# Graph attention edge stage: unrolled groups, one wide VectorE weighting, a PSUM histogram and sixteen row buffers

## What was changed

The edge stage is written out straight, without engine loops, so that addresses are constants and gathers read src_i and dst_i themselves. Feature rows get sixteen buffers, table rows four groups' worth. VectorE scales all twelve heads of a row in one operation; ScalarE instead copies the twelve weights into columns 768 to 779 beside the scaled row, and TensorE sums features and weights in two products instead of three. The histogram accumulates in its PSUM bank over all groups, and the addition on VectorE goes. Flags are spread to twelve heads once for all tiles. The table gathers of group 0 no longer wait for the stores of node_rows.

```diff
+    XR = 4 * EG
+    VW = D + H
...
-        XR = 2 * EG
...
-        vv = scratch("vv", [P, EG, D])
+        vv = scratch("vv", [P, EG, VW])
...
-                base = lap * XR + gb * EG
-                g.tensor_copy(ix_s[:, gb, :], src_i[:, bass.ds(base, EG)]).then_inc(e_ix, 1)
-                g.tensor_copy(ix_d[:, gb, :], dst_i[:, bass.ds(base, EG)]).then_inc(e_ix, 1)
...
+            for n in range(GROUPS):
+                if n >= 4:
+                    g.wait_ge(e_sc, n - 3)
...
+                        out=tg_d[:, n % 4, j, :], out_offset=None, in_=node_table[:, :],
+                        in_offset=bass.IndirectOffsetOnAxis(ap=dst_i[:, t:t + 1], axis=0))\
+                        .then_inc(e_tab[n % 4], 16)
+                if n == 0:
+                    for i in range(NU):
+                        g.wait_ge(a_st[i], 16 * ring_uses(NT, NU, i))
...
-                        g.wait_ge(e_vv, (lap - 1) * XR + slot + 1)
-                        g.wait_ge(e_va, (lap - 1) * XR + slot + 1)
+                    t = n * EG + j
+                    if t >= XR:
+                        g.wait_ge(e_vv, t - XR + 1)
...
+                        out=xg[:, t % XR, :], out_offset=None, in_=node_rows[:, :],
+                        in_offset=bass.IndirectOffsetOnAxis(ap=src_i[:, t:t + 1], axis=0))\
+                        .then_inc(e_x[n % 4], 16)
...
-                mm(bank(2 * b + 1, D - 512), same[:, j, :], vv[:, j, 512:D], start=True, stop=True)
-                mm(bank(2 * b + 1, H, D - 512), same[:, j, :], eem[:, gb, 0, j, :], start=True, stop=True)\
-                    .then_inc(e_mm, 1)
+                mm(bank(2 * b + 1, VW - 512), same[:, j, :], vv[:, j, 512:VW], start=True, stop=True).then_inc(e_mm, 1)
...
-                    for h in range(HV, H):
-                        at = h // 2 * FC + h % 2 * DH
-                        last = nc.scalar.activation(vv[:, j, h * DH:(h + 1) * DH], xg[:, gb * EG + j, at:at + DH],
-                                                    ACT.Copy, scale=eem[:, gb, 0, j, h:h + 1])
+                copy(vv[:, t % EG, D:VW], eem[:, t // EG % 2, 0, t % EG, :]).then_inc(e_va, 1)
...
-                v.tensor_copy(dsc[:, gb, :], dst_f[:, bass.ds(t0, EG)])
-                v.tensor_copy(fb[:, :, :], flag_t[:, bass.ds(t0, EG)].unsqueeze(2).broadcast_to([P, EG, H]))\
-                    .then_inc(e_fb, 1)
...
-                v.tensor_tensor(deg[:, :], deg[:, :], ps[0:ET, 6 * 512:6 * 512 + P], ALU.add).then_inc(e_deg, 1)
...
+                v.tensor_tensor(
+                    vv[:, j, 0:D].rearrange("p (c i d) -> p c i d", i=2, d=DH),
+                    xg[:, t % XR, :].rearrange("p (c f) -> p c f", f=FC)[:, :, 0:2 * DH]
+                    .rearrange("p c (i d) -> p c i d", i=2),
+                    eem[:, n % 2, 0, j, :].rearrange("p (c i) -> p c i", i=2).unsqueeze(3)
+                    .broadcast_to([P, C, 2, DH]), ALU.mult).then_inc(e_vv, 1)
```

More of the change, by code:

```diff
@@ L194, in build @@
         ph = ExitStack()
-        XR = 2 * EG
         dst_row = scratch("dst_row", [P, 2, EG * P], I32)
[L197 to L200, removed]
+        tg_d = scratch("tg_d", [P, 4, EG, TAB])
         sc = scratch("sc", [P, EG, H])
         lk = scratch("lk", [P, EG, H])
-        fb = scratch("fb", [P, EG, H])
+        flagx = scratch("flagx", [P, ET, H])
         flagT = scratch("flagT", [EG * H, P + 1])
@@ L309, in build @@
         e_row = [sem(f"e_row_{i}") for i in range(2)]
-        e_tab = [sem(f"e_tab_{i}") for i in range(2)]
-        e_x = [sem(f"e_x_{i}") for i in range(XR)]
+        e_tab = [sem(f"e_tab_{i}") for i in range(4)]
+        e_x = [sem(f"e_x_{i}") for i in range(4)]
         e_out = [sem(f"e_out_{i}") for i in range(4)]
[L313 to L316, removed]
+        e_sc, e_lk, e_tr, e_flag_ev, e_pm, e_sm, e_dif = sems(
+            "e_sc e_lk e_tr e_flag_ev e_pm e_sm e_dif")
+        e_exp, e_back, e_em, e_hist, e_hot, e_init = sems(
+            "e_exp e_back e_em e_hist e_hot e_init")
         e_vv, e_same, e_mm, e_z, e_za, e_lcp, e_va, go = sems("e_vv e_same e_mm e_z e_za e_lcp e_va go")
@@ L352, in chain_of, with rows_landed @@
             return link
[L354 to L366, removed]
+        def rows_landed(eng, n):
+            eng.wait_ge(e_x[n % 4], 16 * EG * (n // 4 + 1))
         LOGITS = (5, 2)
@@ L454, in _, with row_in @@
                 sp.wait_ge(a_st[i], 16 * ring_uses(NT, NU, i))
[L456 to L470, removed]
-                        sp.wait_ge(e_same, n * EG)
[L472 to L476, removed]
+            def row_in(n):
+                sp.dma_start(dst_row[:, n % 2, :],
+                             dst_padded[n * EG:(n + 1) * EG, :]
+                             .rearrange("k p -> (k p)").partition_broadcast(P)).then_inc(e_row[n % 2], 16)
+            row_in(0)
+            for n in range(GROUPS):
+                if n + 1 < GROUPS:
+                    if n >= 1:
+                        sp.wait_ge(e_same, n * EG)
+                    row_in(n + 1)
+                for t in range(n * EG, (n + 1) * EG):
+                    sp.wait_ge(e_z, t + 1)
+                    sp.wait_ge(e_za, t + 1)
+                    sp.wait_ge(e_lcp, t + 1)
+                    sp.dma_start(seg_rows[t * P:(t + 1) * P, :], zo[:, t % 4, :]).then_inc(e_out[t % 4], 16)
             for j in range(4):
@@ L584, in _ @@
             walk(g, FULL, NU, TAIL, rstd)
-            g.wait_ge(a_tab, NT)
+            g.wait_ge(s_dve, 16)
             g.wait_ge(a_out, 16 * (FULL // NU + 1))
[L590 to L598, removed]
-                    g.sem_inc(go, 1)
-                base = lap * XR + gb * EG
-                g.tensor_copy(ix_s[:, gb, :], src_i[:, bass.ds(base, EG)]).then_inc(e_ix, 1)
-                g.tensor_copy(ix_d[:, gb, :], dst_i[:, bass.ds(base, EG)]).then_inc(e_ix, 1)
[L603 to L606, removed]
+            for n in range(GROUPS):
+                if n >= 4:
+                    g.wait_ge(e_sc, n - 3)
+                    g.sem_inc(go, 1)
@@ L612, in group_rows @@
+                if n == 0:
+                    for i in range(NU):
+                        g.wait_ge(a_st[i], 16 * ring_uses(NT, NU, i))
+                    g.sem_inc(go, 1)
                 for j in range(EG):
-                    slot = gb * EG + j
-                    if not first:
-                        g.wait_ge(e_vv, (lap - 1) * XR + slot + 1)
-                        g.wait_ge(e_va, (lap - 1) * XR + slot + 1)
+                    t = n * EG + j
+                    if t >= XR:
+                        g.wait_ge(e_vv, t - XR + 1)
@@ L782, in _, with logits_out, weights_back, tile_sums @@
             pe.wait_ge(a_tab, NT)
-            def logits_out(lap, gb, n):
-                pe.wait_ge(e_fb, n + 1)
-                if not (isinstance(n, int) and n == 0):
+            def logits_out(n):
+                t0 = n * EG
+                pe.wait_ge(e_lk, n + 1)
+                if n >= 1:
                     pe.wait_ge(e_dif, n)
                     pe.wait_ge(e_flag_ev, n)
-                pe.sem_inc(go, 1)
                 tr(ps[0:EG * H, 4 * 512:4 * 512 + P], lk[:, :, :].rearrange("p k h -> p (k h)"), ident[:, :])
[L792 to L796, removed]
+                tr(ps[0:EG * H, 4 * 512 + P:4 * 512 + 2 * P],
+                   flagx[:, t0:t0 + EG, :].rearrange("p k h -> p (k h)"), ident[:, :]).then_inc(e_tr, 1)
+                pe.wait_ge(e_hot, n + 1)
                 for j in range(EG):
-                    last = mm(ps[0:ET, 6 * 512:6 * 512 + P], hot_hi[:, gb, j, :], hot_lo[:, gb, j, :],
-                              start=(j == 0), stop=(j == EG - 1))
+                    last = mm(ps[0:ET, 6 * 512:6 * 512 + P], hot_hi[:, n % 2, j, :], hot_lo[:, n % 2, j, :],
+                              start=(n == 0 and j == 0), stop=(n == GROUPS - 1 and j == EG - 1))
                 last.then_inc(e_hist, 1)
-            def weights_back(lap, gb, n):
+            def weights_back(n):
                 pe.wait_ge(e_exp, n + 1)
                 pe.wait_ge(e_sm, n + 1)
-                if not (isinstance(n, int) and n == 0):
+                if n >= 1:
                     pe.wait_ge(e_em, n)
-                pe.sem_inc(go, 1)
                 tr(bank(5, EG * H), eeT[:, :], ident[0:EG * H, 0:EG * H])
                 tr(bank(5, EG * H, EG * H), smax[:, :], ident[0:EG * H, 0:EG * H]).then_inc(e_back, 1)
[L812 to L816, removed]
+            def tile_sums(t):
+                j, b = t % EG, t % 2
                 pe.wait_ge(e_same, t + 1)
@@ L819, in tile_sums @@
                 pe.wait_ge(e_va, t + 1)
-                if not (isinstance(t, int) and t < 2):
+                if t >= 2:
                     pe.wait_ge(e_z, t - 1)
@@ L823, in tile_sums @@
                 mm(bank(2 * b), same[:, j, :], vv[:, j, 0:512], start=True, stop=True)
-                mm(bank(2 * b + 1, D - 512), same[:, j, :], vv[:, j, 512:D], start=True, stop=True)
```

(201 more changed lines are left out.)

13 lines of the change are left out of this document (removed).

## The program it belongs to

```python
h = layernorm(x)
ft = einsum('nhd,ed->nhe', h.reshape(n, 12, 64), W_fc)
a1, a2 = (ft * attn_l).sum(-1), (ft * attn_r).sum(-1)
e = leaky_relu(a1[src] + a2[dst], 0.2)
m = segment_max(e, dst)
ee = exp(e - m[dst])
alpha = ee / segment_sum(ee, dst)[dst]
agg = segment_sum(alpha[:, :, None] * ft[src], dst)
x = x + relu(einsum('nhd,ed->nhe', h..., W_res) + agg)
x = x + ffn(layernorm(x))
```

## Where the time went without the edit

| quantity | value |
|---|---|
| time, median of 3 (lowest to highest) | 1204.3 us (1199.35 to 1204.32) |
| profiled execution: time, span | 1203.34 us, 1201.6 us |
| VectorE busy | 876.2 us, 73% |
| TensorE busy | 931.3 us, 78% |
| ScalarE busy | 622.8 us, 52% |
| GpSimd busy | 465.4 us, 39% |

### Its profile

How to read it: one execution, slowest core, us unless ns; L and a number is a source line. 1 busy time by engine, 2 the same in 40 slices (tenths; PEclk the granted TensorE clock), 3 DMA queues, 4 the chain that set the end, 5 groups by cost and what they waited for, 6 DMA issues and landing times.

```text
span 1201.6 us, 26420 instructions
## 1 busy us (share of the span) xinstructions
PE 931.3 (78%) x7622; PEld 747.0 (62%) x7635; DVE 876.2 (73%) x1949; ACT 622.8 (52%) x1563; POOL 465.4 (39%) x791
## 2 busy tenths in 40 slices
PE   2888888256677667745999999999999966768766
PEld 1888888234445444435888888888888745434433
DVE  5777877166787767734999999999999866365545
ACT  1666666246666656604676666666766613112211
POOL 2232233476667666004554445445445431000000
PEclk9999999767877977857999999999999976978889
DMA  3899999467888888587666656665555459999999
GB/s 119 279 328 325 330 339 329 152 198 260 282 273 273 273 261 246 213 321 245 212 216 198 200 188 194 193 192 189 182 183 186 137 217 398 400 372 374 414 414 384
DMA packets 124487, 315.12 MB, mean 262 GB/s; under 512 B 26124, under 2 KB 27640, under 8 KB 124442
## 3 DMA queue, kind: packets, MB, share of 16 engines
q1 hardware_dynamic: 90922, 241.37, 55.8%
q0 software_dynamic: 15488, 51.24, 15.4%
q10 hardware_dynamic: 18032, 21.93, 5.1%
HBM read 202.80 MB, written 126.49 MB: 274 GB/s over the span
## 4 chain that ended last, share of the span: by engine, by line
DVE 32%; PE 20%; DMA 19%; issue 16%; ACT 3%; POOL 3%; DVEq 2%; ACTq 2%; SPq 1%; POOLq 0%
DMA xg<-node_rows,ix_s 8%; DVE gat L1509 6%; DVE x L1512 6%; DMA xa<-x 5%; PE ps L1006 4%; DMA out<-xo 3%; DVE bnn L1514 3%; PE ps L823 3%; PE ps L989 2%; DVE uu L1526 2%; PE ps L764 2%; DVE bnn L1515 2%; PE ps L774 2%; PE ps L974 2%; POOL xg L618 2%
## 5 line engine op out<-in xcount | busy, mean ns | idle before, releaser
L823 PE MATMUL ps<-vv,same 128*128 128x512 f32 x160 | 111.0, 783 | 55.4 <-DVE same L1365 28.9
L914 PE MATMUL ps<-wres,hnT 128*128 128x128 f32 x948 | 120.6, 277 | 2.0 <-ACT hnT L1026 1.8
L764 PE MATMUL ps<-wfc,haT 128*128 128x132 f32 x948 | 121.3, 278 | 0.5 <-ACT table L1026 0.4
L1619 DVE TENSOR_TENSOR xo<-ps,xo 128x768 f32<-128x768 f32 x79 | 75.5, 957 | 57.8 <-PE ps L1006 51.1
L877 PE MATMUL ps<-slT,uT 128*128 128x64 f32 x948 | 114.8, 271 | 0.9 <-ACT uT L1026 0.9
L914 PEld LDWEIGHTS ps<-wres,hnT 128*128 128x128 f32 x948 | 113.3, 194 | 3.4 <-ACT hnT L1026 2.4
L655 POOL DMA_INDIRECT agg<-seg_rows,ixn x80 | 86.9, 1086 | 71.7 <-POOL ixn L652 67.9
L764 PEld LDWEIGHTS ps<-wfc,haT 128*128 128x128 f32 x948 | 113.6, 191 | 1.3 <-issue 0.9
L877 PEld LDWEIGHTS ps<-slT,uT 128*128 128x128 f32 x948 | 112.1, 192 | 1.3 <-ACT uT L1026 1.3
L1026 ACT ACTIVATE haT<-ps 128x768 f32<-128x768 f32 x79 | 64.1, 811 | 78.9 <-PE ps L774 78.8
L618 POOL DMA_INDIRECT xg<-node_rows,ix_s x80 | 85.3, 1066 | 45.0 <-issue 24.6
(11 more groups left out here) (243 smaller groups left out, 2163.9 us busy)
## 6 DMA issues: line engine op xcount, KB each, us to landing
wr<-w SPq DMA_DIRECT2D x32, 1152.0 KB, 14.7
seg_rows<-zo SPq DMA_DIRECT2D x80, 396.0 KB, 4.3
node_rows<-frow SPq DMA_DIRECT2D x78, 396.0 KB, 3.8
xn<-x SPq DMA_DIRECT2D x79, 384.0 KB, 3.4
xa<-x SPq DMA_DIRECT2D x78, 384.0 KB, 4.5
x_dram<-x SPq DMA_DIRECT2D x78, 384.0 KB, 2.5
out<-xo SPq DMA_DIRECT2D x78, 384.0 KB, 11.7
xo<-x_dram ACTq DMA_DIRECT2D x54, 384.0 KB, 12.3
```

The costliest lines, as they stand in the source:

```text
L764: last = mm(bank(4 + 2 * b + c // 3, FC, c % 3 * FC), haT[:, b, c * P:(c + 1) * P], wfc[:, c, :], start=True, stop=True)
L823: mm(bank(2 * b), same[:, j, :], vv[:, j, 0:512], start=True, stop=True)
L914: last = mm(bank(3, P, c * P), hnT[:, c * P:(c + 1) * P], wres[:, :], start=True, stop=True)
```

## Measured

The kernel now needs 3.2% less time.

The changed kernel takes 1164.5 us (median; 1163.9 to 1165.2) against 1203.9 us for the kernel before (1199.4 to 1204.3): a ratio of 0.968, 95% interval 0.965 to 0.971. The profiled execution took 1164.09 us, its span is 1162.3 us.

What follows compares the result with a forecast made beforehand. The edge stage was taken as bound by the gathered rows' arrival and how late gathers may start. From 13.3 to 11.5 us a group, 18 x 1.8 saves 32 us, plus 2 us at the start: 1170 us, between 1152 and 1188.

Steps and rivals of the forecast that it cites:

- faster with 0.91: Whole kernel: chance 0.91 of being faster by over 0.5%; 0.05 within 0.5%, 0.04 slower.
- the depth of the row ring: Edge stage: eight row buffers hold back GpSimd's gathers until weighting frees one; with sixteen the ring leaves the path.
- the 46.2 us: Edge stage: VectorE's total idle time before its first operation on a group, waiting for gathered rows xg to land.
- The new pace of a group: Edge stage: 11.5 us a group instead of 13.3, over 18 groups 32 us less.
- three rates that stood close: Edge stage, per group: GpSimd's gather issue 11.0 us, DMA transfers 11.1 us, VectorE 10.6 us plus short waits.
- 2 at the start: Start of the edge stage: 2 us saved because the index copies vanish.
- plus short waits: Edge stage: VectorE's waits for TensorE, added without a size to its 10.6 us a group.
- what the index copies cost: Edge stage: GpSimd idled 15.5 us with its own index copies; their removal priced at 2 us at the start.
- ScalarE's operations as off the path: Edge stage: ScalarE's loss of 16 operations a group is off the path, but shortens the hand-over; no size given.
- VectorE's as a plain addition: Edge stage: weighting 768 instead of 512 columns adds 1.1 us a group; dropped copies and histogram addition return about 0.6.
- The forecast's way to a slower kernel: Edge stage: VectorE's longer operation stretches during gathers, straight-line code adds instruction loads; 14 us a group, 1218 us; slower 0.04.

## Afterwards

### Why the prediction was right

The kernel before took 1203.9 us, the changed one 1164.5; forecast were 1170 us, between 1152 and 1188, faster with 0.91.

**The main cause is the depth of the row ring,** the number of buffers that gathered feature rows go into. With everything else as in the changed kernel but eight row buffers instead of sixteen the kernel took 1186.2 us, 21.7 us of the 39.4. With the weighting split over VectorE and ScalarE the step from eight to sixteen was worth even more, 1192.1 to 1165.2, 26.9 us. The forecast named that bound: a gather couldn't be issued before its buffer's row was weighted, and VectorE then idled for the landing. That idle time fell from 46.2 us to 20.7, all in the first three groups, and GpSimd's wait for weighted rows from 20.4 to 4.5 us. The forecast took the 46.2 us whole; 20.6 of them stood ahead of the first two groups, whose buffers are empty in either kernel.

The other 17.7 us come in steps: loops written out and nothing else 1203.3 us; then without index, flag and dst copies, with the histogram left in PSUM and more table buffers, 1192.1; then all twelve heads on VectorE, 1186.2; then sixteen buffers, 1164.5.

**The new pace of a group was sized right.** Forecast were 11.5 us, from three rates that stood close: 11.0 for issuing the gathers, 11.1 for the transfers, and 10.6 plus waits for VectorE. The steady groups took 11.47 us. VectorE is busy 10.3 us of each (134.85 of 150; forecast 10.6) and waits 0.94 us for TensorE. Which of the three binds was left open, and a run answers it: with one VectorE operation of 0.6 us done twice in a group, the groups took 12.09 us and the kernel 1177.5, 12.9 us more for 12.0 added. It is VectorE. The transfers take 11.0 us a group, near the forecast (0.96 of 11.47), but leave off being the limit as soon as VectorE gets longer. Gathers were issued faster than forecast, at 0.98 us and 0.30 between them, 10.2 us a group.

**The sum.** Of 34 us forecast, 32 in the groups and 2 at the start, the profiled executions show 34.4 up to the start of the fix-up: 30.3, 2.5, and 1.6 behind the last logits. The other 5 us of the difference lie in later stages that the change doesn't touch; why those were shorter isn't settled. That the pace came out to 0.03 us has luck in it: of the three rates the issue was forecast 0.8 us too long, VectorE's work 0.3, and its wait for TensorE was only called short.

**What the forecast didn't look for: VectorE's wait for TensorE.** The forecast left it as it was, "plus short waits". Between the first and the last group's logits it halved, from 34.6 to 17.0 us, 17.6 us beside the 23.5 that the wait for rows lost. The ring didn't do that: with eight buffers and all else as in the changed kernel the wait was already 16.5 us; with eight buffers and split weighting it was 24.7. How much of it is the product and the hand-over that fell away, and how much TensorE's granted clock (0.83 before, 0.94 after in the middle of the stage), no run separates. The two waits also trade against each other: with the loops alone written out the kernel took as long as before, at 28.3 us for TensorE and 41.6 for rows.

**The step that failed: what the index copies cost.** The forecast saw that GpSimd idled 15.5 us because of its copies of the indices, and priced only 2 us at the start of the stage. With the copies put back on GpSimd into a loop-free kernel with eight buffers and split weighting, the time rose from 1192.1 to 1199.1 us, by the intervals 2 to 12 us. In the profiled executions 4.4 us of it lie ahead of the first logits, more than the 2 us priced, and 4.7 us in the groups, for which the forecast had no term. The gather behind the copies starts 1.16 us after the one ahead, where 0.30 us is usual, but a group got only 0.25 us longer, as GpSimd's wait for ScalarE's weighting fell from 44.6 to 29.3 us. The forecast's total didn't suffer, since it set the new pace by the three rates and not by what each removed wait gives back.

**A second one: ScalarE's operations as off the path, and VectorE's as a plain addition.** The forecast added 1.1 us a group for VectorE's wider operation and took nothing off for ScalarE's four heads beyond a shorter hand-over. With eight buffers giving all twelve heads to VectorE was worth 6.0 us (1192.1 to 1186.2): VectorE waited 14.2 us less for rows and 8.2 less for TensorE. GpSimd waited as long for a freed buffer, 44.8 us for VectorE instead of 44.6 for ScalarE, so that ScalarE freed the buffers late is not what made the difference. With sixteen buffers it was worth nothing either way: with the weighting split again the kernel took 1165.2 us. The narrower operation frees 1.1 us a group on VectorE, but its idle time for TensorE rises from 18.9 to 31.8 us; the chain that ended last then runs through ScalarE's four heads and TensorE's sums behind them. The wide operation thus cost no time and saved none.

**The forecast's way to a slower kernel didn't come.** It was that VectorE's wider operation would stretch while gathers are issued, and that straight-line code would load more instructions. Instruction loading moved 0.67 MB instead of 0.59 over the whole kernel. The 80 scalings of 768 columns took 940 to 993 ns, 948 on average, while gathers were issued, against 957 for an operation of 768 columns in the last stage without them.

### What to carry to other kernels

When an engine idles for a gather although no engine and no queue is full, follow the chain around once: if it goes from landing to consumer to freed buffer to next issue, the ring is too short. Here its depth was worth 22 to 27 us, and everything else in the change, taken step by step, 18. Look where a wait stands before counting it: the first groups of a stage wait for their rows whatever the ring's depth. Price a small operation ahead of the issue in such a circle by its delay and not by its busy time, and take the delay as an upper bound: 0.86 us of it made a group 0.25 us longer. Whether it becomes free once the ring is deep wasn't tried. Moving work from one engine to another when both feed a third must be priced by the third one's waits: of 1.1 us a group taken off the limiting engine 0.6 came back as waits.

### What the hardware showed that was not expected

- TensorE's granted clock over the same 150 us of the edge stage was 0.83 before and 0.94 after, between its levels of 1.2 and 2.4 GHz, and the mean 128x512 product, over the whole stage, went from 783 to 687 ns. In the second case it was busy less of the stretch (96.3 against 104.5 us), and its idle times were 2.2 us at the longest where they had been 2.4 to 2.6 and once 3.7. With split weighting and eight buffers the clock was 0.91, with the loops alone written out 0.80, with the index copies put back 0.84. What moved it no run shows: with sixteen buffers and split weighting the idle times were again 2.6 us and the clock was 0.92.
- Issuing one gather took GpSimd 1.07 us on average before and 0.98 after. Most take 0.94 us; some in the other kernels took 1.4 to 1.8. The long ones need neither loops nor a short ring: the kernel with sixteen buffers and split weighting, which has no loops, shows 1.08 us for its table gathers from 240 to 440 us. What stretches them wasn't tried.
- A row gather landed 3.8 to 8.4 us after its issue began in the kernel before, 5.1 in the median, and 3.9 to 8.0 us, 6.0 in the median, in the changed one, whose DMA engines were 96% busy in the middle of the stage instead of 85%. The chain that ended last shows 8.56 us once, while the ring of sixteen filled for the first time.
